# Two cross attention layers: the softmax maximum is subtracted by VectorE instead of inside ScalarE's exponential

## The chip, the core and the metric

One NeuronCore of a Trainium2 chip runs the whole kernel. The metric is the time of the device in microseconds (us), from launch to the end of the program. The engines are TensorE (PE in the profile), VectorE (DVE), ScalarE (ACT), GpSimd (POOL) and SyncE (SP), which only issues DMAs here. Each engine executes its own instructions in order and waits on semaphores for the others.

## The reference

x has shape (2, 2048, 512), the context (2, 77, 512), the mask (2, 2048, 77). Both layers attend from x to the 77 keys of the context; all in float32.

```python
def _L0_xattn_ref(x, y, mask, Wq, bq, Wk, bk, Wv, bv):      # one head
    q = jnp.einsum('bsd,ed->bse', x, Wq) + bq
    k = jnp.einsum('btd,ed->bte', y, Wk) + bk
    v = jnp.einsum('btd,ed->bte', y, Wv) + bv
    scores = jnp.where(mask == 0, NEG, jnp.einsum('bsd,btd->bst', q, k))
    attn = jax.nn.softmax(scores, axis=-1)
    return jnp.einsum('bst,btd->bsd', attn, v) + x

def _L1_xattn_ref(query, key_value, ...):                   # 16 heads of 32
    Q, K, V = ...          # projections with bias, split into heads
    scores = jnp.einsum('bhqd,bhkd->bhqk', Q, K) / np.sqrt(D_K)
    attn = jax.nn.softmax(scores, axis=-1)
    context = jnp.einsum('bhqk,bhkd->bhqd', attn, V)        # heads joined again
    x = context @ W_o.T + b_o + query
    mu, var = mean(x), mean(square(x - mu))
    return (x - mu) / jnp.sqrt(var + LN_EPS) * ln_gamma + ln_beta

x = _L0_xattn_ref(x, ctx_1024, ...); x = _L1_xattn_ref(x, ctx_1024, ...)
```

## The kernel before

Everything that depends only on the context is computed first, during the first 44 us: keys and values of both layers, and products of weights that let layer 0's value and output projections be folded into layer 1's query (u_a, u_b) and output (v0_a, v0_b).

Then the 4096 rows of x are worked through in 8 **blocks** of 512 rows, each of 4 tiles of 128 rows. A block has 4 **units**; a unit k is one group of four heads, with g = k % 4 its place in the block b = k // 4. For each unit PE makes the scores of four heads over the four tiles (`scores`, line 921, into the PSUM banks ps_s, 128 rows x 4 tiles x 77 keys a head), transposes the probabilities (`transposes`, line 932, into ps_t), multiplies them by the values (`context`, line 947, into ps_pv), and makes the next unit's query (`query`, line 907, into ps_q). Between these stand shares of the previous block's output projection (`output`, line 972, into ps_out), and in g == 0 the next block's layer 0 scores (`layer0`, line 868). The softmax of layer 0 runs on DVE and ACT in g == 1, and its result is transposed by PE in g == 3 (`transpose0`, line 881, into ps_pv).

The order on every engine is written out by hand in functions named `step(i, k)`, one for each engine; nothing schedules it. PE's step k works on the scores of unit k and the transposes and context of unit k-1, and the small steps in it are cut to fit by the tables OUT_AT and OUT_END. One head's softmax of layer 1 passes from engine to engine:

- DVE `largest` (line 668): the negated maximum mx of ps_s over the 77 keys, for four tiles at once (308 elements per partition).
- ACT `exps` (line 488): four exponentials, one a tile, each with its column of mx as bias, from ps_s into prob in SBUF.
- DVE `inverse_sums` (lines 675, 677): the sum and its reciprocal rc.
- POOL `scale_probs` (line 350): prob times rc.
- PE `transposes`, ACT `leave_pt` (line 497): the copy to pt, and PE `context`.

Matrix products are split into a high and a low part that PE takes as float32r. x is rounded to x_h, and POOL makes the rest x_l (`x_rest`, line 329). DVE makes x_h for all blocks but the first (`round_x`, line 564), two chunks of 512 elements in g == 1 and two in g == 2. The context is rounded by ACT to ct_h (line 503), and DVE makes the rest ct_l of unit k-2 in step k (`ct_rest`, line 683). Layer 0's probabilities are rounded by ACT to p0_a (line 453); DVE makes the rest p0_l (line 622). SP then moves parts of both by three DMAs (line 274), for which the last two matmuls of the next query wait.

PE's waits around the change are these:

```python
wait(pe, exp_done, heads(i, k, 0))            # scores: the banks ps_s are read
wait(pe, ctl_ready, CH * blocks(i, b) - 2)    # transpose0: ps_pv is read
wait(pe, y_done, TILES * blocks(i, b) + t)    # output: the bank ps_out is read
```

The layer norm of a block is done a block later: DVE adds x (`residual`, line 693), takes the statistics and the variance (lines 700 to 719), POOL takes the root (line 358), DVE makes the offset nb (line 727), ACT normalises (line 509), POOL applies gamma and beta (lines 366, 368). In g == 0 ACT's `normalise` stands ahead of `round_q` (line 459), which copies the query from PSUM to q for the next scores.

## Time and profile before

| | |
|---|---|
| median of 3 runs | 414.82 us (413.18 to 416.59) |
| the profiled execution | 413.24 us |
| its span, first to last instruction | 411.4 us |
| what lies around the span | 1.8 us |
| granted clock of TensorE | 1.00, the full 2.4 GHz |
| PE, DVE, ACT, POOL busy | 95%, 70%, 64%, 53% of the span |
| longest chain, by engine | PE 83%, DMA 6%, ACT 5%, DVE 3% |

The profile is one execution, and its time is about a microsecond and a half under the median. Engines overlap, so the shares do not add up. Busy times of neighbouring short instructions overlap too: an instruction's own duration includes filling and emptying the engine, and the next one starts before it ends. So in a queue the distance from start to start counts, and for the engine waiting for a result the end counts. A block takes 44.4 us when it is in its regular form, four units of 9.2 to 12.2 us.

### The profile page before, as it was taken

Reading aid. Unit: us, or ns where it says so; the run is one execution under the profiler, and the core shown is the slowest. Engines: PE = TensorE matmul, PEld = TensorE weight load, DVE = VectorE, ACT = ScalarE, POOL = GpSimd, SP = SyncE. Lnnn points to the kernel's source line nnn. Section 1 sums busy time; section 2 is a strip of 40 time slices with the busy share of each in tenths; the row PEclk is TensorE's granted clock in tenths of the full one; section 3 lists DMA queues with packets and bytes.
Section 4 is the critical chain, followed back from the end, with each engine's and each line's share of the span. In section 5 each row is a group of like instructions: output and inputs, shape, how many; then the busy total and the mean of one; then the engine's idle time right before and its main releaser. Section 6 shows DMA issues by size and latency. Waiting matters only on the chain.

```text
span 411.4 us, 12169 instructions
## 1 busy us (share of the span) xinstructions
PE 390.6 (95%) x4968; PEld 295.9 (72%) x4968; DVE 289.6 (70%) x707; ACT 261.4 (64%) x779; POOL 218.3 (53%) x242
## 2 busy tenths in 40 slices
PE   3999999699999999999999999999999999999994
PEld 3896855478777877777768777777777776777663
DVE  0135577558866888669866996688867986657787
ACT  0423777676658675895588665867589558776820
POOL 0310258423547754776537754775477654773541
PEclk9999999999999999999999999999999999999999
DMA  7994104400015210423042401520052301252022
GB/s 249 399 336 143 59 2 134 140 11 2 3 38 190 84 48 2 175 80 104 0 148 82 130 2 40 188 104 28 2 175 83 101 2 31 78 154 79 2 102 102
DMA packets 19229, 39.44 MB, mean 96 GB/s; under 512 B 1865, under 2 KB 5449, under 8 KB 18151
## 3 DMA queue, kind: packets, MB, share of 16 engines
q1 hardware_dynamic: 18599, 37.72, 26.7%
q10 hardware_dynamic: 576, 0.96, 0.7%
q8 instruction: 39, 0.64, 0.6%
q14 instruction: 15, 0.12, 0.1%
HBM read 26.49 MB, written 8.39 MB: 85 GB/s over the span
## 4 chain that ended last, share of the span: by engine, by line
PE 83%; DMA 6%; ACT 5%; DVE 3%; SPq 2%; issue 1%; DVEq 0%
PE ps_q L907 21%; PE ps_out L972 19%; PE ps_t L932 13%; PE ps_s L921 7%; PE ps_pv L947 7%; PE ps_out L868 4%; DMA p_b<-p_l 4%; PE ps_s L844 4%; SPq L274 2%; PE ps_s L990 2%; ACT prob L488 1%; ACT pt L497 1%; PE ps_pv L881 1%; DMA raw<-in_w0k 1%; PE ps_pv L844 1%
## 5 line engine op out<-in xcount | busy, mean ns | idle before, releaser
L350 POOL TENSOR_TENSOR prob<-prob,rc 128x308 f32<-128x308 f32 x128 | 91.2, 719 | 142.1 <-DVE rc L677 141.9
L488 ACT ACTIVATE prob<-ps_s,mx 128x77 f32<-128x77 f32 x512 | 121.7, 323 | 0.7 <-DVE mx L668 0.7
L497 ACT ACTIVATE pt<-ps_t 77x512 f32<-77x512 f32 x128 | 76.2, 596 | 62.2 <-PE ps_t L932 61.5
L675 DVE TENSOR_REDUCE sm<-prob 128x4 f32<-128x308 f32 x128 | 59.5, 465 | 36.5 <-ACT prob L488 36.5
L932 PE MATMUL ps_t<-ident,prob 128*77 128x128 f32 x512 | 79.2, 277 | 2.3 <-ACT pt L497 2.3
L932 PEld LDWEIGHTS ps_t<-ident,prob 128*77 128x77 f32 x512 | 61.7, 147 | 20.4 <-issue 6.3
L668 DVE TENSOR_REDUCE mx<-ps_s 128x4 f32<-128x308 f32 x128 | 54.6, 469 | 25.0 <-PE ps_s L921 24.9
L329 POOL TENSOR_TENSOR x_l<-x_raw,x_h 128x512 fp32r<-128x512 f32 x32 | 44.3, 1389 | 25.5 <-ACT x_h L441 15.3
L907 PE MATMUL ps_q<-x_h,wq_h 128*128 128x512 f32 x128 | 53.5, 418 | 0.0
L907 PE MATMUL ps_q<-x_h,wq_l 128*128 128x512 f32 x128 | 53.1, 415 | 0.0
L921 PEld LDWEIGHTS ps_s<-k1T,q 32*64 32x64 f32 x2048 | 25.8, 130 | 27.5 <-issue 14.7
L972 PE MATMUL ps_out<-wo_h,ct_h 128*128 128x512 f32 x112 | 45.0, 402 | 0.0
L972 PE MATMUL ps_out<-wo_l,ct_h 128*128 128x512 f32 x112 | 44.8, 400 | 0.0
L972 PE MATMUL ps_out<-wo_h,ct_l 128*128 128x512 f32 x112 | 44.7, 399 | 0.0
L503 ACT ACTIVATE ct_h<-ps_pv 128x512 fp32r<-128x512 f32 x32 | 19.2, 599 | 37.7 <-PE ps_pv L947 37.7
L907 PE MATMUL ps_q<-x_l,wq_h 128*128 128x512 f32 x128 | 42.1, 412 | 0.0
L366 POOL TENSOR_TENSOR y<-y,rows_sb 128x512 f32<-128x512 f32 x26 | 33.5, 1287 | 5.5 <-ACT y L509 5.5
L368 POOL TENSOR_TENSOR y<-y,rows_sb 128x512 f32<-128x512 f32 x26 | 33.5, 1288 | 2.0
L947 PE MATMUL ps_pv<-pt,v 77*32 77x512 f32 x256 | 34.0, 602 | 0.3 <-ACT pt L497 0.2
L921 PE MATMUL ps_s<-k1T,q 32*64 32x77 f32 x2048 | 31.1, 238 | 1.5 <-issue 0.7
L907 PEld LDWEIGHTS ps_q<-x_h,wq_l 128*128 128x128 f32 x128 | 24.2, 189 | 3.4 <-issue 0.2
L907 PEld LDWEIGHTS ps_q<-x_h,wq_h 128*128 128x128 f32 x128 | 24.2, 189 | 3.3 <-issue 0.3
(114 smaller groups left out, 592.7 us busy)
## 6 DMA issues: line engine op xcount, KB each, us to landing
x_raw<-in_xT SPq DMA_DIRECT2D x8, 1024.0 KB, 6.1
y<-in_x SPq DMA_DIRECT2D x28, 256.0 KB, 2.7
out<-y SPq DMA_DIRECT2D x28, 256.0 KB, 2.0
p_b<-p_a SPq DMA_DIRECT2D x8, 154.0 KB
mask_sb<-in_mask SPq DMA_DIRECT2D x7, 154.0 KB, 5.5
raw<-in_w0k SPq DMA_DIRECT2D x2, 512.0 KB, 6.8
raw<-in_w0q SPq DMA_DIRECT2D x2, 512.0 KB, 10.3
raw<-in_w0v SPq DMA_DIRECT2D x1, 1024.0 KB, 12.5
```

The costliest lines, as they stand in the source:

```text
L329: nc.gpsimd.tensor_tensor(x_l[:, b % 2, c], x_raw[:, c], f32(x_h[:, b % 2, c]), ALU.subtract).then_inc(xl_ready, 1)
L350: nc.gpsimd.tensor_tensor(ap, ap, wide(rc[:, k % 2, h], KEYS), ALU.mult).then_inc(prob_done, 1)
L366: nc.gpsimd.tensor_tensor(y[:, t], y[:, t], rows_sb[:, 0], ALU.mult).then_inc(gamma_done, 1)
L488: e = nc.scalar.activation(prob[:, k % 2, h, t], ps_s[:, h, t * KEYS:(t + 1) * KEYS], ACT.Exp, bias=mx[:, k % 2, h, t:t + 1])
L497: nc.scalar.activation(pt[:, h], ps_t[0:KEYS, :], ACT.Copy).then_inc(pt_ready, 1)
L668: nc.vector.reduce_max(mx[:, k % 2, h], ps_s[:, h, 0:TILES * KEYS].rearrange("p (t k) -> p t k", k=KEYS), AX_X, negate=True).then_inc(max_ ...
L675: nc.vector.reduce_sum(sm[:, k % 2, h], prob[:, k % 2, h], AX_X).then_inc(sum_done, 1)
L907: mm = nc.tensor.matmul(ps_q[:], w, v, start=(m == 0), stop=(m == QUERY - 1))
L921: mm = nc.tensor.matmul(ps_s[r:r + P // 2, h, t * KEYS:(t + 1) * KEYS], q[rows_of, k % 2, t * P + r:t * P + r + P // 2], k1T[rows_of, g, b ...
L932: mm = nc.tensor.transpose(ps_t[0:KEYS, t * P:(t + 1) * P], prob[:, k % 2, h, t], ident[:])
L947: mm = nc.tensor.matmul(ps_pv[rows_of, :], v1[:, b % 2, own], pt[:, h], start=True, stop=True)
L972: mm = nc.tensor.matmul(ps_out[:], w, v, start=(m == 0), stop=(m == OUTPUT - 1))
```

## The change

It changes what three engines do in each head of layer 1, and where x is rounded. DVE gets a new step `shift`: it reads the scores from ps_s, adds the negated maximum and writes prob. ACT's exponential then works in place on prob, one instruction for the head's four tiles. Since the exponential no longer reads ps_s, PE's scores and its last output matmuls wait for `shift_done` in place of `exp_done`. `round_x` moves from DVE to ACT, in other places of the step.

```diff
@@ -163,7 +163,7 @@
         q_ready, exp_done, pt_ready, cth_ready = sem("q_ready"), sem("exp_done"), sem("pt_ready"), sem("cth_ready")
         xh_ready, exp0_done, p0h_ready, z_done = sem("xh_ready"), sem("exp0_done"), sem("p0h_ready"), sem("z_done")
 
-        max_done, sum_done, rcp_done = sem("max_done"), sem("sum_done"), sem("rcp_done")
+        max_done, shift_done, sum_done, rcp_done = sem("max_done"), sem("shift_done"), sem("sum_done"), sem("rcp_done")
         ctl_ready, y_done, bn_done, nb_done = sem("ctl_ready"), sem("y_done"), sem("bn_done"), sem("nb_done")
         last_gamma_done, last_beta_done = sem("last_gamma_done"), sem("last_beta_done")
         last_mv_done, last_ve_done, last_rs_done = sem("last_mv_done"), sem("last_ve_done"), sem("last_rs_done")
@@ -434,11 +434,14 @@
                     src = banks[c // 2][:, 0:2 * BATCH * KEYS].rearrange("p (e k) -> p e k", e=2)[:, c % 2]
                     nc.scalar.activation(to[:, c], src, ACT.Identity, bias=bias[:, c:c + 1], scale=scale).then_inc(ready, 1)
 
-            def round_first_x():
-
-                act.wait_ge(ld_xT, 16)
-                for c in range(CH):
-                    nc.scalar.activation(x_h[:, 0, c], x_raw[:, c], ACT.Copy).then_inc(xh_ready, 1)
+            def round_x(i, b, first, last):
+
+                if not block_exists(i, b):
+                    return
+                wait(act, ld_xT, 16 * (blocks(i, b) + 1))
+                wait(act, q_done, CH * blocks(i, b - 1))
+                for c in range(first, last):
+                    nc.scalar.activation(x_h[:, b % 2, c], x_raw[:, c], ACT.Copy).then_inc(xh_ready, 1)
 
             def exp0(i, b):
                 if not block_exists(i, b):
@@ -461,7 +464,7 @@
 
             act.wait_ge(ld_cols, 16)
             leave(bank[1:3], mm_k0T, k0T, cols_sb[:, 1], k0T_ready)
-            round_first_x()
+            round_x(0, 0, 0, CH)
             leave(bank[5:7], mm_v0T, v0T, cols_sb[:, 2], v0T_ready)
             exp0(0, 0)
             act.wait_ge(ld_w1q, 16)
@@ -483,10 +486,8 @@
             def exps(i, k, h):
                 if not unit_exists(i, k):
                     return
-                wait(act, max_done, heads(i, k, h) + 1)
-                for t in range(TILES):
-                    e = nc.scalar.activation(prob[:, k % 2, h, t], ps_s[:, h, t * KEYS:(t + 1) * KEYS], ACT.Exp, bias=mx[:, k % 2, h, t:t + 1])
-                e.then_inc(exp_done, 1)
+                wait(act, shift_done, heads(i, k, h) + 1)
+                nc.scalar.activation(prob[:, k % 2, h], prob[:, k % 2, h], ACT.Exp).then_inc(exp_done, 1)
 
             def leave_pt(i, k, h):
                 if not unit_exists(i, k):
@@ -523,14 +524,22 @@
                     round_p0(i, b + 1)
                 leave_pt(i, k - 1, 1)
                 exps(i, k, 1)
+                if g == 1:
+                    round_x(i, b + 1, 0, 1)
                 leave_pt(i, k - 1, 2)
                 exps(i, k, 2)
+                if g == 1:
+                    round_x(i, b + 1, 1, 2)
+                if g == 2:
+                    round_x(i, b + 1, 2, 3)
                 if g == 3:
                     normalise(i, b - 1, 0)
                 leave_pt(i, k - 1, 3)
                 exps(i, k, 3)
                 if g == 1:
                     exp0(i, b + 1)
+                if g == 2:
+                    round_x(i, b + 1, 3, CH)
                 if g == 3:
                     normalise(i, b - 1, 1)
                 if k == UNITS:
@@ -554,15 +563,6 @@
 
         @block.vector
         def _(dve):
-            def round_x(i, b, first, last):
-
-                if not block_exists(i, b):
-                    return
-                wait(dve, ld_xT, 16 * (blocks(i, b) + 1))
-                wait(dve, q_done, CH * blocks(i, b - 1))
-                for c in range(first, last):
-                    nc.vector.tensor_copy(x_h[:, b % 2, c], x_raw[:, c]).then_inc(xh_ready, 1)
-
             def layer0_leave(i, b):
 
                 if not block_exists(i, b):
@@ -668,6 +668,14 @@
                 nc.vector.reduce_max(mx[:, k % 2, h], ps_s[:, h, 0:TILES * KEYS].rearrange("p (t k) -> p t k", k=KEYS),
                                      AX_X, negate=True).then_inc(max_done, 1)
 
+            def shift(i, k, h):
+
+                if not unit_exists(i, k):
+                    return
+                wait(dve, max_done, heads(i, k, h) + 1)
+                nc.vector.tensor_tensor(prob[:, k % 2, h], ps_s[:, h, 0:TILES * KEYS].rearrange("p (t k) -> p t k", k=KEYS),
+                                        wide(mx[:, k % 2, h], KEYS), ALU.add).then_inc(shift_done, 1)
+
             def inverse_sums(i, k, h):
                 if not unit_exists(i, k):
                     return
@@ -733,9 +741,13 @@
                     residual(i, b - 1, 2)
                 largest(i, k, 0)
                 largest(i, k, 1)
+                shift(i, k, 0)
+                shift(i, k, 1)
                 ct_rest(i, k - 2)
                 largest(i, k, 2)
                 largest(i, k, 3)
+                shift(i, k, 2)
+                shift(i, k, 3)
                 if g == 3:
                     p0_rest(i, b + 1)
                 if k == UNITS:
@@ -770,10 +782,7 @@
                     residual(i, b - 1, 1)
                     statistics(i, b - 1, 1)
                 inverse_sums(i, k, 2)
-                if g == 1:
-                    round_x(i, b + 1, 0, 2)
                 if g == 2:
-                    round_x(i, b + 1, 2, CH)
                     variance(i, b - 1, 0)
                 inverse_sums(i, k, 3)
                 if type(i) is int and k == 1:
@@ -913,7 +922,7 @@
                     return
                 b, g = k // CH, k % CH
                 wait(pe, q_ready, units(i, k) + 1)
-                wait(pe, exp_done, heads(i, k, 0))
+                wait(pe, shift_done, heads(i, k, 0))
                 for t in range(TILES):
                     for r in range(0, P, P // 2):
                         for h in range(GROUP_HEADS):
@@ -977,7 +986,7 @@
 
                 own = slice(t * P, (t + 1) * P)
                 if first == 0:
-                    wait(pe, exp_done, GROUP_HEADS * (UNITS - 1) + t + 1)
+                    wait(pe, shift_done, GROUP_HEADS * (UNITS - 1) + t + 1)
                 else:
                     wait(pe, last_added, t + 1)
                     wait(pe, ctl_ready, CH * LAST + (last - 3) // 3 + 1)
```

On DVE in g == 3 (y is the output row, mx the maxima, ct the context's rest, p_l the rest of layer 0's probabilities) there stood before:

```order
L693 TENSOR_TENSOR y<-ps_out,y 128x512 [waits ld_x2,out_done]
L668 TENSOR_REDUCE mx<-ps_s 128x4 [waits s_done] x2
L683 TENSOR_TENSOR ct_l<-ps_pv,ct_h 128x512 [waits cth_ready]
L668 TENSOR_REDUCE mx<-ps_s 128x4 [waits s_done] x2
L622 TENSOR_TENSOR p_l<-ps_pv,p_a 77x512 [waits p0h_ready]
L675 TENSOR_REDUCE sm<-prob 128x4 [waits exp_done]
```

and with the change:

```order
L701 TENSOR_TENSOR y<-ps_out,y 128x512 [waits ld_x2,out_done]
L668 TENSOR_REDUCE mx<-ps_s 128x4 [waits s_done] x2
L676 TENSOR_TENSOR prob<-ps_s,mx 128x308 [waits max_done] x2
L691 TENSOR_TENSOR ct_l<-ps_pv,ct_h 128x512 [waits cth_ready]
L668 TENSOR_REDUCE mx<-ps_s 128x4 [waits s_done] x2
L676 TENSOR_TENSOR prob<-ps_s,mx 128x308 [waits max_done] x2
L622 TENSOR_TENSOR p_l<-ps_pv,p_a 77x512 [waits p0h_ready]
```

Two shifts stand between the second maximum and ct_l, four ahead of p_l.

On DVE in g == 0, from the first maximum's neighbour ct_l to nb, the offset of the layer norm, there stood before:

```order
L683 TENSOR_TENSOR ct_l<-ps_pv,ct_h 128x512 [waits cth_ready]
L668 TENSOR_REDUCE mx<-ps_s 128x4 [waits s_done] x2
L709 TENSOR_TENSOR both<-bn 128x6 [waits bn_done]
L710 TENSOR_TENSOR diff<-bn 128x2
L712 TENSOR_SCALAR within<-both 128x2 [waits both_done]
L715 SCALAR_TENSOR_TENSOR between<-diff 128x2 [waits diff_done]
L719 TENSOR_TENSOR ve<-within,between 128x2 [waits between_done,within_done]
L675 TENSOR_REDUCE sm<-prob 128x4 [waits exp_done]
L677 RECIPROCAL rc<-sm 128x4 [waits sum_done]
L727 SCALAR_TENSOR_TENSOR nb<-both,rs 128x2 [waits rs_done]
```

and with the change (two maxima and two shifts stand ahead of its first row):

```order
L676 TENSOR_TENSOR prob<-ps_s,mx 128x308 [waits max_done] x2
L691 TENSOR_TENSOR ct_l<-ps_pv,ct_h 128x512 [waits cth_ready]
L668 TENSOR_REDUCE mx<-ps_s 128x4 [waits s_done] x2
L676 TENSOR_TENSOR prob<-ps_s,mx 128x308 [waits max_done] x2
L717 TENSOR_TENSOR both<-bn 128x6 [waits bn_done]
L718 TENSOR_TENSOR diff<-bn 128x2
L720 TENSOR_SCALAR within<-both 128x2 [waits both_done]
L723 SCALAR_TENSOR_TENSOR between<-diff 128x2 [waits diff_done]
L727 TENSOR_TENSOR ve<-within,between 128x2 [waits between_done,within_done]
L683 TENSOR_REDUCE sm<-prob 128x4 [waits exp_done]
L685 RECIPROCAL rc<-sm 128x4 [waits sum_done]
L735 SCALAR_TENSOR_TENSOR nb<-both,rs 128x2 [waits rs_done]
```

The offset has moved back by four shifts.

On ACT in g == 1, from the pt copy of head 2 (its neighbours are the exponentials of layer 1 and, in m, of layer 0), there stood before:

```order
L488 ACTIVATE prob<-ps_s,mx 128x77 x3
L497 ACTIVATE pt<-ps_t 77x512 [waits t_done]
L488 ACTIVATE prob<-ps_s,mx 128x77 [waits max_done]
L488 ACTIVATE prob<-ps_s,mx 128x77 x3
L497 ACTIVATE pt<-ps_t 77x512 [waits t_done]
L488 ACTIVATE prob<-ps_s,mx 128x77 [waits max_done]
L488 ACTIVATE prob<-ps_s,mx 128x77 x3
L447 ACTIVATE m<-m 128x308 [waits sub0_done]
L459 ACTIVATE q<-ps_q,cols_sb 128x512 [waits q_done]
```

and with the change, from the rounding ahead of the same copy on:

```order
L444 ACTIVATE x_h<-x_raw 128x512 [waits q_done,ld_xT]
L498 ACTIVATE pt<-ps_t 77x512 [waits t_done]
L490 ACTIVATE prob<-prob 128x308 [waits shift_done]
L444 ACTIVATE x_h<-x_raw 128x512 [waits q_done,ld_xT]
L498 ACTIVATE pt<-ps_t 77x512 [waits t_done]
L490 ACTIVATE prob<-prob 128x308 [waits shift_done]
L450 ACTIVATE m<-m 128x308 [waits sub0_done]
L462 ACTIVATE q<-ps_q,cols_sb 128x512 [waits q_done]
```

Each group of four exponentials is one instruction, and two roundings of x stand behind the exponentials of heads 1 and 2, ahead of the next pt copies.

## Rows read from the trace of the kernel before

**Rows 1.** The page, busy us (share of the span) and instructions of each engine.
```profile
PE 390.6 (95%) x4968; PEld 295.9 (72%) x4968; DVE 289.6 (70%) x707; ACT 261.4 (64%) x779; POOL 218.3 (53%) x242
```

**Rows 2.** Waits: engine, line, waited for: us in total, times, longest.
```profile
ACT pt L497 <- PE ps_t L932: 61.5, 103, 2.3
...
PE ps_t L932 <- ACT pt L497: 2.3, 3, 0.8
```

**Rows 3.** Timeline of PE, unit g == 3: start us, us, instruction, shapes, count.
```profile
206.50 0.41 PE L972 MATMUL ps_out<-wo_h,ct_h 128*128 128x512 f32 x1
206.75 0.39 PE L972 MATMUL ps_out<-wo_h,ct_l 128*128 128x512 f32 x1
207.25 0.63 PE L881 MATMUL ps_pv<-ident,m 128*77 128x128 f32 x4
```

**Rows 4.** Timeline of DVE, the same unit; idle time before and releaser in brackets.
```profile
205.64 0.86 DVE L668 TENSOR_REDUCE mx<-ps_s 128x4 f32<-128x308 f32 x2 [0.55 <-PE ps_s L921]
206.42 0.68 DVE L683 TENSOR_TENSOR ct_l<-ps_pv,ct_h 128x512 fp32r<-128x512 f32 x1
207.01 0.85 DVE L668 TENSOR_REDUCE mx<-ps_s 128x4 f32<-128x308 f32 x2
208.54 0.69 DVE L622 TENSOR_TENSOR p_l<-ps_pv,p_a 77x512 fp32r<-77x512 f32 x1 [0.68 <-ACT p_a L453]
```

**Rows 5.** Timelines of PE and DVE, first and last of the seven blocks.
```profile
73.69 0.63 PE L881 MATMUL ps_pv<-ident,m 128*77 128x128 f32 x4 [1.05 <-DVE ct_l L683]
...
339.96 0.68 DVE L683 TENSOR_TENSOR ct_l<-ps_pv,ct_h 128x512 fp32r<-128x512 f32 x1
...
340.79 0.63 PE L881 MATMUL ps_pv<-ident,m 128*77 128x128 f32 x4
```

**Rows 6.** Chain that ended last, one block earlier: start us, us, what.
```profile
164.04 0.82 SPq L274
...
165.65 4.22 DMA p_b<-p_l
```

**Rows 7.** Groups by line: busy us, mean ns | idle before.
```profile
L488 ACT ACTIVATE prob<-ps_s,mx 128x77 f32<-128x77 f32 x512 | 121.7, 323 | 0.7 <-DVE mx L668 0.7
...
L564 DVE CAST x_h<-x_raw 128x512 fp32r<-128x512 f32 x28 | 14.1, 545 | 0.0
...
L447 ACT ACTIVATE m<-m 128x308 f32<-128x308 f32 x8 | 3.8, 469 | 4.6 <-DVE m L605 4.6
...
L573 DVE TENSOR_TENSOR m<-ps_out,c 128x308 f32<-128x308 f32 x8 | 3.8, 479 | 7.7 <-PE ps_out L868 7.2
...
L441 ACT ACTIVATE x_h<-x_raw 128x512 fp32r<-128x512 f32 x4 | 2.2, 617 | 1.9 <-DMA x_raw<-in_xT 1.9
```

**Rows 8.** Line 709 (ns min/median/max), then timelines, unit g == 0.
```profile
L709 DVE TENSOR_TENSOR both<-bn x13: 134/895/1258, 111.6 to 376.8; 128x6 f32<-128x6 f32 x13
...
218.65 1.29 POOL L368 TENSOR_TENSOR y<-y,rows_sb 128x512 f32<-128x512 f32 x1
...
219.08 0.88 DVE L709 TENSOR_TENSOR both<-bn 128x6 f32<-128x6 f32 x1
...
222.56 0.16 DVE L727 SCALAR_TENSOR_TENSOR nb<-both,rs 128x2 f32<-128x2 f32 x1 [1.47 <-POOL rs L358]
...
222.63 0.95 ACT L488 ACTIVATE prob<-ps_s,mx 128x77 f32<-128x77 f32 x4
...
223.46 0.82 ACT L509 ACTIVATE y<-y,nb,rs 128x512 f32<-128x512 f32 x1
...
224.17 0.69 ACT L459 ACTIVATE q<-ps_q,cols_sb 128x512 f32<-128x512 f32 x1
...
225.17 0.95 PE L921 MATMUL ps_s<-k1T,q 32*64 32x77 f32 x64
```

**Rows 9.** Timelines of DVE and PE, unit g == 1.
```profile
188.76 0.69 DVE L693 TENSOR_TENSOR y<-ps_out,y 128x512 f32<-128x512 f32 x1 [0.25 <-issue]
...
190.01 0.39 PE L972 MATMUL ps_out<-v_a,p_a 128*128 128x512 f32 x1
```

## The prediction

> **What bounds the kernel now.** I read the busy shares first [rows 1]. The reader is to see that PE is at 95% and nothing else is above 70%. In the list of waits PE's largest entry for another engine, once the weights are loaded, is 2.3 us behind ACT's pt over the whole program, while ACT waits 61.5 us for PE [rows 2]. So there is little idle time on PE to win back, and what counts is whether PE is made to wait anywhere. I therefore went along PE's timeline looking for matmuls that already start just when something arrives. There is one such place in every block, in the third unit of four (g == 3): transpose0, line 881. Its matmul starts at 207.25 [rows 3], and the DVE instruction it waits for, ct_l, starts at 206.42 and takes 0.68, so it ends at 207.10 [rows 4]. That leaves 0.15 us. The same 0.15 stands in all seven blocks that have this step: the first is at 73.69, where the row itself names ct_l as releaser, and the last has ct_l ending at 340.64 and the transpose at 340.79 [rows 5]. A chance meeting would vary; a constant distance says that ct_l releases PE each time. PE's own previous matmul started at 206.75, and the one before it at 206.50, so at that pace PE would have been there about 0.25 us earlier [rows 3]. The place is on the path with no slack at all.
>
> Behind it hangs a second chain: transpose0, p_a on ACT, DMA issues on SP of 0.8 us each, a 4.22 us DMA, and then PE's last two matmuls of the query [rows 6]. All of that starts from transpose0, so whatever delays transpose0 moves both PE and this chain by the same amount.
>
> **The change, part by part.**
>
> *ACT.* Removed: 512 exponentials. Four of them take 0.95 us from the first start to the last end [rows 8]; the group's sum is 121.7 us [rows 7]. Added: 128 exponentials of 308 elements in place from SBUF. The nearest row is the mask softmax's own one, 0.469 us each [rows 7]: 128 x 0.469 = 60 us. Added too: 28 roundings of x, as the four first ones on ACT, 2.2 / 4 = 0.56 us each in sum and up to 0.6: 16 to 17 us. ACT goes from 261 to about 217 us. Since PE's largest wait for ACT was 2.3 us, that frees an engine that was not the limit, and I credit nothing.
>
> *The roundings' own place.* They stand where ACT waits for PE anyway (before the pt copies of heads 2 and 3), and x_raw has been in SBUF since the layer 0 matmuls of the unit before. I cost them at nothing; that holds as long as ACT's idle time before pt, 61.5 us in all against 17 us of roundings, covers them [rows 2].
>
> *DVE.* Removed: 28 casts, 14.1 us [rows 7]. Added: 128 shifts. Each reads PSUM and a small operand and writes SBUF; the nearest row is line 573, 3.8 us for 8, so 0.48 us a piece [rows 7]. From start to start such 308-element instructions take 0.39 to 0.40 (two reductions span 0.86, each 0.47 long [rows 4]). So 128 x 0.48 = 61 us is added, and DVE goes from 290 to about 337 us, 82% of the span. That is below PE's share, but DVE is in order, and the shifts stand at the head of each unit.
>
> *The term that decides.* In each unit two shifts now stand between the second maximum and ct_rest. So in g == 3 ct_l comes 2 x 0.40 = 0.80 us later, and with it transpose0, PE behind it, p_a and the DMA chain. Seven blocks: 7 x 0.80 = 5.6 us. Nothing gives this back: PE was already arriving 0.25 us early, and the DMA chain starts from the same event. From below, the pitch of a shift could be 0.39; from above 0.48, its whole duration: 5.5 to 6.7 us.
>
> *The low part of p0.* p0_rest now stands behind all four shifts, 1.6 us. DVE was idle from about 207.8 to 208.54 before it, waiting for p_a [rows 4]; p_a itself is now 0.8 later. 207.8 + 1.6 = 209.4 against p_a at 209.3: 0.1 us late, and SP reaches the issue that needs p_l only 0.1 us after that, since p_l ended at 209.23 and SP's first issue occupied it until about 209.35; the one in the block before is at 164.04 with 0.82 [rows 6]. Cost zero; if a shift took 0.48 start to start it would be 0.2 to 0.3 a block, 2 us in all.
>
> *Unit g == 0, the offset nb.* ACT waits there for nb, and round_q, which the next scores need, is queued behind that wait. DVE's path to nb is 1.6 us longer. But its instruction at 219.08, six elements per partition, took 0.88 us, ending just after POOL's instruction at 218.65 + 1.29 [rows 8]. The same form takes as little as 0.134 elsewhere [rows 8]: it is held while POOL works. 1.6 us later POOL is through, so about 0.75 us of the 1.6 is absorbed and nb comes 0.85 us later, at about 223.6 for a normalise that began at 223.46 [rows 8]. q then ends at 225.0, and the scores start at 225.17 without it being late. Cost zero; if nothing is absorbed, 0.4 to 0.5 us in five blocks, 2.3 us.
>
> The Trainium skill, page "SBUF — State Buffer", section "Who interferes with whom", says that a DVE instruction with two SBUF inputs contends with a GpSimd one that reads SBUF, and the loser is blocked for the whole instruction. The 0.88 us row agrees. By that rule the shift, with only one input in SBUF, is not held, which fits line 573, of the same kind, with a mean of 0.479 [rows 7]; were it held, every unit's shifts could wait for POOL, and the time would be that of the second rival below.
>
> *Unit g == 1, y of the first tile.* The next output tile's first matmul, at 190.01, needs y, ended at 189.45 [rows 9]; with the 0.15 us between releaser and matmul the slack is 0.4 us here and 0.6 to 1.0 in the other blocks. DVE is 1.6 us later, less what POOL used to cost it in front (two instructions again with two SBUF inputs), 0.7 to 0.9 us net. That is at most 0.5 us late in the tightest block and in time in the loosest; I put in 0.2 us for all blocks together, with 0 and 4.5 us (nothing absorbed in any block) as ends.
>
> **Sum.** 5.6 + 0.2 = 5.8 us on the profiled execution's 413.24 us: 419.0. That execution was a quick one; on the median of the runs, 414.82, the same addition gives 420.6. I predict 420.5.
>
> **Rivals.**
> *Hidden after all, no measurable change.* Change of this kernel by about 1% (4.1 us) is what a measurement can tell. For it: ACT is relieved by 44 us; if PE's whole 2.3 us behind pt went [rows 2], and about 1 us in small waits for q, 5.8 - 3.3 = 2.5 us would be left: 417.3. Against: those waits are mostly the latency of a pt copy between two neighbouring transposes, which a shorter exponential does not shorten. A faster result is its extension: the 0.95 us groups of exponentials, halved, would have to be what holds back q at the start of every unit, 31 times 0.2 us or more, 6 us, which would cancel the 5.8 and leave 414.8, and pass 1% faster only from some 0.33 us a unit on. The timeline shows scores starting on PE's own context matmuls in most units, so it has little room. Chance of the first 0.22, of the extension going over 1% 0.03.
> *DVE becomes the second limit.* All small slacks are overrun because nothing is absorbed: 5.6 + 2.3 + 4.5 + 2 = 14.4 us, 429 us. For it: in g == 1 DVE runs without idle time from its first maximum to the first y already. Against: the casts go out of exactly these two units, 1.2 us each. Half of it on top of the 5.6, some 424 to 425, is more likely than the whole. Chance 0.2.
> *The change does not do what it says,* a single long exponential costing as much as four short: excluded by the 0.469 us row.
>
> **Chances.** Forecast (418 to 423) 0.55; hidden 0.22; faster 0.03; DVE limit 0.2. The range 416.5 to 426 leaves out the lower half of the hidden case and the upper third of the DVE case, about 0.2 together. Slower by over 1% is above 419.0: all of the DVE case, nearly all of the forecast: 0.72. Within 1%: 0.25. Faster 0.03.
>
> **What the profile after should show.** transpose0 in g == 3 still 0.15 us behind ct_l, with PE idle before it by about 1 us instead of 0.25; the block 45.2 us long instead of 44.4; the DMA chain unchanged in length; DVE near 337 and ACT near 217 us; scores not waiting for q in g == 0. I am wrong if a shift costs other than 0.40 us in DVE's queue, if new gaps of PE appear ahead of the first matmul of an output tile, or if PE gains something in units where I see it saturated.

## The result, and the profile after

The changed kernel takes 420.5 us (median of 4 runs, 419.09 to 421.94) against 414.81 for the kernel before on the same chip: a ratio of 1.0136, with a 95% interval of 1.0081 to 1.0192. It is slower by 1.4%, or 5.7 us; 420.5 was forecast. The profiled execution took 420.0 us, with a span of 418.2 and a mean granted clock of 0.999.

The busy times of the page, to be laid beside [rows 1], show what the change does to the engines:

```profile
PE 390.8 (93%) x4968; PEld 295.4 (71%) x4968; DVE 311.8 (75%) x807; ACT 218.2 (52%) x423; POOL 214.5 (51%) x242
```

PE does the same work as before in a longer span, so the loss is idle time of PE. ACT lost 43 us and DVE gained 22. The waits of the whole program say whose work PE now stands still for (columns as in [rows 2]):

```profile
PE ps_pv L890 <- DVE ct_l L691: 7.2, 7, 1.8
PEld ps_q L916 <- DMA p_b<-p_l: 4.1, 6, 1.7
...
ACT y L510 <- DVE nb L735: 2.5, 5, 0.5
...
PE ps_t L941 <- ACT pt L498: 2.3, 3, 0.8
...
PEld ps_out L981 <- DVE y L701: 1.2, 4, 0.4
```

The first line is new in this size. Before, the same wait stood in the list once with 1.1 us, the one at 73.69 in [rows 5]; now it comes seven times. PE's 2.3 us behind pt are what they were in [rows 2]: a shorter exponential took nothing off them. The DMA wait is also the same, 4.1 us in six places (before: 4.1 in six).

DVE's timeline in the unit g == 3 of the same block as [rows 4]:

```profile
207.93 0.86 DVE L668 TENSOR_REDUCE mx<-ps_s 128x4 f32<-128x308 f32 x2 [1.19 <-PE ps_s L930]
208.71 0.85 DVE L676 TENSOR_TENSOR prob<-ps_s,mx 128x308 f32<-128x308 f32 x2
209.48 0.68 DVE L691 TENSOR_TENSOR ct_l<-ps_pv,ct_h 128x512 fp32r<-128x512 f32 x1
...
210.85 0.85 DVE L676 TENSOR_TENSOR prob<-ps_s,mx 128x308 f32<-128x308 f32 x2
211.62 0.68 DVE L622 TENSOR_TENSOR p_l<-ps_pv,p_a 77x512 fp32r<-77x512 f32 x1
```

and PE's there, as in [rows 3]:

```profile
209.02 0.40 PE L981 MATMUL ps_out<-wo_h,ct_l 128*128 128x512 f32 x1
210.31 0.63 PE L890 MATMUL ps_pv<-ident,m 128*77 128x128 f32 x4 [0.89 <-DVE ct_l L691]
```

The two shifts take 209.48 - 208.71 = 0.77 us from first start to the start of ct_l. ct_l ends at 209.48 + 0.68 = 210.16, and transpose0 starts 0.15 us later, the same 0.15 as before. PE's previous matmul started at 209.02; before, 0.50 us passed between these two starts [rows 3], now 1.29. DVE itself waited 1.19 us for the scores just before its first maximum, so it was not short of time; the order of its instructions made ct_l late.

The chain that ended last, in the block before that (164 us, as [rows 6]), runs through exactly these instructions:

```profile
162.41 0.87 DVE mx L668 x2
163.28 0.77 DVE prob L676 x2
164.05 0.61 DVE ct_l L691
164.66 0.14 issue
164.79 0.65 PE ps_pv L890 x4
...
167.70 4.22 DMA p_b<-p_l
```

The reader is to see that `DVE prob L676 x2`, the two shifts, stands in the chain with its full 0.77 us, and that what follows transpose0 has kept its length, down to the DMA's 4.22 us [rows 6].

To see where the 6.8 us between the two profiled executions lie, I took from PE's timeline the start of each unit's scores and added the distances by g. The last column runs to the end of the span, so a row adds up to the span:

| us | until the first scores | g == 0 (8) | g == 1 (8) | g == 2 (8) | g == 3 (7) | after the last scores |
|---|---|---|---|---|---|---|
| before | 43.80 | 72.24 | 95.62 | 89.83 | 79.46 | 30.50 |
| after | 43.29 | 73.05 | 96.97 | 89.83 | 84.41 | 30.66 |
| difference | -0.51 | +0.81 | +1.35 | 0 | **+4.95** | +0.16 |

The units g == 3 hold 4.95 us of it, 0.52 to 0.87 in each of the seven. Units g == 2, in which four shifts also stand and nothing urgent comes behind them, lost nothing. Of the +0.81 and +1.35 a large part is pauses of PE for which the profile names no releaser; they are taken apart below.

The new group of ACT (columns as in [rows 7]):

```profile
L490 ACT ACTIVATE prob<-prob 128x308 f32<-128x308 f32 x128 | 57.6, 452 | 4.7 <-DVE prob L676 1.7
```

### The profile page after: what moved, and what is told of

The parts are those of the page before. It is cut to its first block, busy times and chain, and to the rows that moved or that the text cites. A ratio compares the mean times of both kernels' runs of the same rounds, so it can differ in the third digit from the quotient of the medians.

```text
span 418.2 us, 11925 instructions
## 1 busy us (share of the span) xinstructions
PE 390.8 (93%) x4968; PEld 295.4 (71%) x4968; DVE 311.8 (75%) x807; ACT 218.2 (52%) x423; POOL 214.5 (51%) x242
## 4 chain that ended last, share of the span: by engine, by line
PE 80%; DVE 7%; DMA 6%; SPq 2%; issue 1%; POOL 1%; ACT 1%; DVEq 0%
PE ps_q L916 22%; PE ps_out L981 18%; PE ps_t L941 12%; PE ps_pv L956 7%; PE ps_s L930 7%; PE ps_out L877 4%; DMA p_b<-p_l 4%; PE ps_s L853 4%; DVE mx L668 2%; SPq L274 2%; DVE prob L676 2%; DMA raw<-in_w0k 1%; PE ps_pv L890 1%; DVE ct_l L691 1%; PE ps_s L999 1%
## 5 line engine op out<-in xcount | busy, mean ns | idle before, releaser
L490 ACT ACTIVATE prob<-prob 128x308 f32<-128x308 f32 x128 | 57.6, 452 | 4.7 <-DVE prob L676 1.7
L676 DVE TENSOR_TENSOR prob<-ps_s,mx 128x308 f32<-128x308 f32 x128 | 54.6, 467 | 0.0
L329 POOL TENSOR_TENSOR x_l<-x_raw,x_h 128x512 fp32r<-128x512 f32 x32 | 40.7, 1278 | 15.1 <-ACT x_h L444 15.1
```

The costliest lines, as they stand in the source:

```text
L329: nc.gpsimd.tensor_tensor(x_l[:, b % 2, c], x_raw[:, c], f32(x_h[:, b % 2, c]), ALU.subtract).then_inc(xl_ready, 1)
L490: nc.scalar.activation(prob[:, k % 2, h], prob[:, k % 2, h], ACT.Exp).then_inc(exp_done, 1)
L676: nc.vector.tensor_tensor(prob[:, k % 2, h], ps_s[:, h, 0:TILES * KEYS].rearrange("p (t k) -> p t k", k=KEYS), wide(mx[:, k % 2, h], KEYS) ...
```

## The experiments

Times are medians; each ratio is against the kernel before, run on the same chip, with its 95% interval. Kernels whose name begins with a are made from the changed kernel, those with b from the kernel before.

**ct_l late, without any shift.** In the kernel before, ct_rest goes behind all four maxima, in every unit; no work is added.

```diff
                 largest(i, k, 1)
-                ct_rest(i, k - 2)
                 largest(i, k, 2)
                 largest(i, k, 3)
+                ct_rest(i, k - 2)
```

> The kernel before, with one line moved: in every unit ct_rest stands behind all four maxima, not behind two. No work is added. Theory 1 (ct_l releases transpose0 in g == 3, and what is put ahead of it is paid in full): ct_l comes 2 x 0.39 = 0.78 us later, transpose0 still 0.15 us behind it, each of the seven g == 3 units 0.75 to 0.8 us longer, 5.3 us in all, about 420. Rival 2 (the loss of the change is VectorE's added load, 55 us of shifts): the load is the same as before, so the time stays at 414.8 within 1 us.

Measured: 421.85 us, ratio 1.0179 (1.0131 to 1.0226). DVE's and PE's timelines at 164 us:

```profile
164.53 1.63 DVE L668 TENSOR_REDUCE mx<-ps_s 128x4 f32<-128x308 f32 x4 [0.57 <-PE ps_s L921]
166.08 0.68 DVE L683 TENSOR_TENSOR ct_l<-ps_pv,ct_h 128x512 fp32r<-128x512 f32 x1
...
166.90 0.63 PE L881 MATMUL ps_pv<-ident,m 128*77 128x128 f32 x4 [0.88 <-DVE ct_l L683]
```

Two maxima ahead of ct_l do what two shifts do: PE waits 0.88 us (after: 0.89), and the list of waits has 7.1 us in seven places (after: 7.2 in seven). Six of the units g == 3 are 0.74 to 1.01 us longer than before (after: 0.52 to 0.87). The first is 2.14 us longer, which brings the sum to 86.66 us. In it the granted clock of TensorE was 0.50, which is 1.2 GHz, from 75.6 to 82.4 us; PE had stood still for 1.82 us behind ct_l until 74.67. The row gives the busy time of PE, PEld, DVE, ACT and POOL in this stretch, then the clock, the DMA share and GB/s:

```profile
75.60:82.40 6.80, 6.03 (x20) 4.70 (x19) 2.55 (x7) 3.23 (x11) 1.67 (x3) 0.50 0.53 174
```

A slowdown of the size of the change's comes from this one order, with DVE's work as it was. The clock is not what makes it: the profile of the changed kernel has no such stretch until its last 1.1 us, and has lost its 4.95 us in g == 3 all the same. It can add to it, though. Of the executions of the four kernels with a late ct_l (the changed one, this one and two below), 14 of 17 had a mean granted clock of 0.994 or less, against 14 of 83 in the other experiments; how much of the medians that makes is not separated here.

**The shifts kept, ct_l on time.** In the changed kernel, ct_rest goes back behind the second maximum, ahead of the shifts.

```diff
                 largest(i, k, 1)
+                ct_rest(i, k - 2)
                 shift(i, k, 0)
                 shift(i, k, 1)
-                ct_rest(i, k - 2)
                 largest(i, k, 2)
```

> The changed kernel, with ct_rest ahead of the first two shifts, behind two maxima as before the change; p0_rest still behind all four shifts. Theory 1 in its simplest form: the g == 3 units lose their 0.7 us, 5 us in all, 415.5. Theory 1 with the second chain counted: ct_l and transpose0 are on time again, but p_a is then ready at 2.9 us after VectorE's first maximum and p_l starts only 3.7 to 3.8 us after it, so p_l is 0.8 us late, SP's issue of its DMAs is 0.7 us late, and PE waits that long for p_b<-p_l in place of ct_l: the unit stays about 0.5 to 0.7 us long, 419 to 420. Rival 2 (VectorE's load): no change, 420.5, with PE's losses spread over the units.

Measured: 413.24 us, ratio 0.9972 (0.9946 to 0.9999). All 128 shifts are there and the loss is gone; the units g == 3 take 77.88 us. DVE and PE at 161 us:

```profile
161.19 0.86 DVE L668 TENSOR_REDUCE mx<-ps_s 128x4 f32<-128x308 f32 x2 [1.19 <-PE ps_s L930]
161.97 0.68 DVE L691 TENSOR_TENSOR ct_l<-ps_pv,ct_h 128x512 fp32r<-128x512 f32 x1
...
162.80 0.63 PE L890 MATMUL ps_pv<-ident,m 128*77 128x128 f32 x4
```

ct_l ends at 162.65 and transpose0 follows after 0.15 us, where it stands in the kernel before: 2.6 us after the scores began. Yet the units g == 3 are 1.6 us shorter in sum than before. The difference is at the block's end, and the DMA is one part of it. The issues on SP and the weight load that waits for them:

```profile
164.09 0.82 SPq L274 DMA_DIRECT2D p_b<-p_a  x1
165.59 0.71 SPq L274 DMA_DIRECT2D p_a<-p_l  x1
166.34 0.79 SPq L274 DMA_DIRECT2D p_b<-p_l  x1
167.24 0.46 SPq L246 DMA_DIRECT2D x_raw<-in_xT  x1
...
169.72 0.19 PEld L916 LDWEIGHTS ps_q<-p_a,u_a 128*128 128x128 f32 x1 [0.29 <-DMA p_b<-p_l]
```

p_l is now late, so the issue that needs it starts at 165.59, 0.68 us after the first is through; before, the three followed each other without a gap, the third at 165.65 [rows 6]. In this block both kernels have transpose0 at the same time (162.80, before 162.75). The last DMA is issued 0.69 us later than before and lands 0.19 us earlier: 3.3 us after its issue, not 4.22. So a late p_l costs nothing by itself, and the expectation that counted this DMA as one fixed length was wrong. The other part is on ACT and shows three experiments on, in the kernel before with p_l late.

**p_l on time as well.** To the edit above is added that p0_rest goes ahead of shifts 2 and 3.

```diff
                 largest(i, k, 3)
+                if g == 3:
+                    p0_rest(i, b + 1)
                 shift(i, k, 2)
                 shift(i, k, 3)
-                if g == 3:
-                    p0_rest(i, b + 1)
```

> The changed kernel, with ct_rest ahead of the first two shifts and p0_rest ahead of the last two. Theory 1 with the second chain: both releases are on time, the g == 3 units are back at 11.3 to 11.4 us, 5 us less than the changed kernel, 415.5; what is left over the kernel before is the loss in g == 1, about 1 us. Rival 2 (VectorE's load): no change, 420.5, since every shift is still there.

Measured: 414.55 us, ratio 0.999 (0.9964 to 1.0015), the kernel before to within what can be told. g == 3 takes 79.04 us, and the wait for the DMA is back at 4.1 us in six places, from 3.1 in seven: p_l on time is 1.2 us worse in these units than p_l late. With ct_l and p_l both on time, the whole of the shifts and the whole of ACT's relief together leave the time where it was.

**Only p_l on time.** The same edit on the changed kernel, with ct_rest left where the change has it.

```diff
                 largest(i, k, 3)
+                if g == 3:
+                    p0_rest(i, b + 1)
                 shift(i, k, 2)
                 shift(i, k, 3)
-                if g == 3:
-                    p0_rest(i, b + 1)
```

> The changed kernel, with p0_rest ahead of the last two shifts and ct_rest left behind the first two. Theory 1 with the second chain: p_l was not late in the changed kernel, since p_a is late by the same 0.77 us as ct_l, so nothing is won: 420 to 421, g == 3 units 12.0 to 12.2 us. The rival that the loss comes over p_l and the DMA alone (theory 3): 415.5, as the four shifts ahead of it are then two.

Measured: 420.21 us, ratio 1.0132 (1.0088 to 1.0176); g == 3 takes 84.69 us against 84.41 in the changed kernel. Nothing of the loss comes from p_l.

**p_l late in the kernel before.** To test the DMA's part by itself, p0_rest goes behind the first sum and the statistics of tile 2.

```diff
                 largest(i, k, 3)
-                if g == 3:
-                    p0_rest(i, b + 1)
...
                 if g == 3:
                     statistics(i, b - 1, 2)
+                    p0_rest(i, b + 1)
```

> The kernel before, with p0_rest alone moved back in g == 3, behind the first head's sum and one statistics instruction, so that p_l is ready some 0.5 us later. Simple chain: the last two moves are issued 0.4 us later, and TensorE's last query matmuls wait that much longer for p_b<-p_l: g == 3 at 11.7 us, 2.5 to 3 us in all, 417.5. The other reading, from a run in which p_l came 0.7 us later and the unit was still shorter: moves issued apart land sooner after their issue than moves issued back to back, and g == 3 is at 11.15 to 11.3 us, 413.9 to 414.8.

Measured: 414.59 us, ratio 1.0001 (0.9975 to 1.0027). SP and the weight loads at 165 us, then ACT and PE at the block's end:

```profile
164.61 0.82 SPq L274 DMA_DIRECT2D p_b<-p_a  x1
165.72 0.71 SPq L274 DMA_DIRECT2D p_a<-p_l  x1
166.48 0.79 SPq L274 DMA_DIRECT2D p_b<-p_l  x1
...
169.99 0.19 PEld L906 LDWEIGHTS ps_q<-p_a,u_a 128*128 128x128 f32 x1
...
170.54 0.85 ACT L509 ACTIVATE y<-y,nb,rs 128x512 f32<-128x512 f32 x1
171.24 0.71 ACT L459 ACTIVATE q<-ps_q,cols_sb 128x512 f32<-128x512 f32 x1
...
172.01 0.95 PE L920 MATMUL ps_s<-k1T,q 32*64 32x77 f32 x64 [0.17 <-ACT q L459]
```

The load for u_a carries no wait any more: the DMA was down by then, at most 3.5 us after its issue. Over the program the weight loads' wait for it falls from 4.1 us in six places to 1.7 in one. Yet the units g == 3 gained only 0.5 us: six of the seven now last 11.27 to 11.29 us, which is also what the three shortest lasted before. What holds them there is ACT, where q stands behind the exponentials and the normalisation without any idle time, and PE waits 0.17 us for q. In the kernel with shifts and ct_l on time, the same q waits for PE instead:

```profile
170.48 0.69 ACT L462 ACTIVATE q<-ps_q,cols_sb 128x512 f32<-128x512 f32 x1 [0.56 <-PE ps_q L916]
```

and its units last 11.05 to 11.17 us although their weight load still waits 0.2 to 0.3 us for the DMA in five of seven. So at this place the shorter exponential does reach PE once ct_l is on time. Units g == 0 and g == 1 gave back more than the 0.5 us in this profile, and the time did not move.

**The load behind the DMA held back.** In the kernel before, SP waits until the three DMAs have landed before it issues the next block's x, a load of 1024 KB (the same wait, for 96, stands ahead of the first such load and is left out here).

```diff
                 stack_probs(0, b)
+                if b < BLOCKS:
+                    sp.wait_ge(p0_stacked, 48 * (b + 1))
                 next_inputs(0, b)
```

> The kernel before, with SP waiting until the three moves of p0 have landed before it issues the next load of x, 1 MB, which it issued right behind them. Theory 4 (the last move lands late because its 2 KB packets share the DMA engines with the load's 8 KB packets): p_b<-p_l lands 0.5 to 1 us earlier than 4.2 us after its issue, and PE's wait for it, 0.13 to 0.3 us a block, goes: 1 to 2 us in all, 413 to 414. Against it: the load lands some 3 us later, and layer0 in g == 0 may then wait for x. Rival (the 4.2 us are a fixed latency of the DMA): nothing changes, or a loss where x is late.

Measured: 414.69 us, ratio 0.9993 (0.997 to 1.0015). SP and the weight loads:

```profile
165.50 0.79 SPq L274 DMA_DIRECT2D p_b<-p_l  x1
168.93 0.34 SPq L246 DMA_DIRECT2D x_raw<-in_xT  x1
...
169.26 0.19 PEld L910 LDWEIGHTS ps_q<-p_a,u_a 128*128 128x128 f32 x1
```

The issues follow each other as closely as before, but the landing releases SP 3.4 us after the third issue instead of 4.22, and the weight load no longer waits. So 0.8 us of the 4.22 go with the load that is issued 0.9 us behind it. The Trainium skill, page "DMA: Bandwidth & Descriptors", section "Two DMAs through the same engine are not ordered", says that within one queue of one DMA engine descriptors start in order but are pipelined. A load behind could by that be under way before the small one is done, which would fit these 0.8 us; no run here shows that it is the cause. The units g == 3 gained 1.2 us (78.30), 0.7 of it in the first; the other six are at 11.26 to 11.29 us, where PE again waits for q. It did not reach the time either. In the profile, an execution of 416.27 us, units g == 1 are 3.2 us longer; 1.42 of that is one pause of PE without a releaser, in the unit that took 13.84 us instead of 12.4.

**ct_l first of all.** In the kernel before, ct_rest in g == 3 goes ahead of both maxima.

```diff
+                if g == 3:
+                    ct_rest(i, k - 2)
                 largest(i, k, 0)
                 largest(i, k, 1)
-                ct_rest(i, k - 2)
+                if g != 3:
+                    ct_rest(i, k - 2)
```

> The kernel before, with ct_rest ahead of all four maxima in g == 3 only. Theory 1: transpose0 was already waiting 0.25 us for ct_l in the kernel before; now ct_l ends about 206.1 where it ended at 207.10, PE arrives first and is not held: each of seven g == 3 units 0.25 us shorter, 1.8 us in all, about 413.0. Rival: the 0.15 us between ct_l and transpose0 and the 0.25 us ahead are PE's own turn-round, no wait, and nothing changes: 414.8.

Measured: 413.49 us, ratio 0.997 (0.9937 to 1.0004). The units g == 3 fall to 76.86 us, 2.6 less than before, so the place was on the path in the kernel before too. In the profile the units k = 4 and k = 16 took 10.77 and 10.65 us instead of 9.22, which eats the gain. In k = 4 the granted clock was 0.50 from 82.2 to 85.6 us; PE had stood still for 2.18 us behind the DMA until 80.04 and was busy from then on. k = 16 is taken up below.

**The roundings alone.** In the kernel before, only the change's move of round_x from DVE to ACT: the first pair of lines below is in ACT's step, the rest in DVE's. ACT's three other calls, in g == 1 and g == 2, and the function itself are left out.

```diff
+                if g == 1:
+                    round_x(i, b + 1, 0, 1)
...
-                if g == 1:
-                    round_x(i, b + 1, 0, 2)
                 if g == 2:
-                    round_x(i, b + 1, 2, CH)
                     variance(i, b - 1, 0)
```

> The kernel before, with the rounding of x alone moved to ScalarE, in the places where the change puts it. Theory 1: VectorE has slack in g == 3 already (0.55 us idle ahead of the maxima), so ct_l does not move: 414.8, within 1 us; the copies of pt behind a rounding come 0.2 to 0.3 us later at most, which nothing on TensorE waits for. Rival: the roundings on ScalarE delay pt, and part of the change's loss in g == 1 is theirs: g == 1 units 0.1 to 0.3 us longer, 416.

Measured: 415.65 us, ratio 1.0014 (0.999 to 1.0038). g == 3 takes 79.69 us (before: 79.46), g == 1 96.04 (95.62). That part of the change costs nothing that can be told and gives nothing either.

**The shifts, with the roundings left on DVE.** The opposite edit on the changed kernel: round_x goes out of ACT's step (left out here) and back into the DVE steps that it had before.

```diff
                 inverse_sums(i, k, 2)
+                if g == 1:
+                    round_x(i, b + 1, 0, 2)
                 if g == 2:
+                    round_x(i, b + 1, 2, CH)
                     variance(i, b - 1, 0)
```

> The changed kernel, with the rounding of x back on VectorE where it stood before the change. Theory 1: VectorE in g == 2 had about 0.3 us to spare ahead of the next scores; with two casts of 0.6 us back in it the residual and the maxima of g == 3 start 0.6 to 0.9 us later and ct_l with them, so g == 3 gets 0.6 us longer again, and g == 1 loses a little in y: about 4 to 5 us more than the changed kernel, 425. Rival: where x is rounded does not matter (ScalarE's and VectorE's idle time cover it either way): 420.5.

Measured: 424.58 us, ratio 1.024 (1.0198 to 1.0282), some 4 us slower than the changed kernel. DVE at 163 us:

```profile
162.82 0.68 DVE L702 TENSOR_TENSOR y<-ps_out,y 128x512 f32<-128x512 f32 x1
163.43 0.85 DVE L669 TENSOR_REDUCE mx<-ps_s 128x4 f32<-128x308 f32 x2
...
164.97 0.67 DVE L692 TENSOR_TENSOR ct_l<-ps_pv,ct_h 128x512 fp32r<-128x512 f32 x1
```

Here the first maximum starts with no idle time, straight behind y, 1.6 us after the scores began; in the changed kernel DVE had waited 1.19 us and started 1.0 us after them. ct_l ends 3.8 us after the scores instead of 3.2, and g == 3 takes 87.41 us. This is the second rival of the prediction, DVE as a limit, at the 424 to 425 us of its milder form. The move of the roundings kept the changed kernel out of it, and could do so because it empties DVE in the very two units ahead of g == 3.

**y earlier in g == 1.** To the second experiment is added that tile 0's residual goes ahead of the second sum.

```diff
+                if g == 1 and b <= LAST:
+                    residual(i, b - 1, 0)
                 inverse_sums(i, k, 1)
                 if k == UNITS - 1:
                     last_gamma(2, 1)
-                if g == 1 and b <= LAST:
-                    residual(i, b - 1, 0)
```

> The changed kernel with ct_rest ahead of the shifts, and the first tile's residual in g == 1 ahead of the second head's sum, 0.6 us earlier. Theory 1 for g == 1: the 0.1 to 0.2 us by which these units were longer than before are TensorE's wait for y; they go, 1 us in all less than with ct_rest alone moved, 412.3. Rival: the g == 1 units are long for another reason (pauses without a releaser) and stay at 12.3 to 12.8 us, 413.2.

Measured: 412.64 us, ratio 0.9971 (0.9944 to 0.9998). PE's weight loads no longer wait for y at all (1.8 us in five places without this edit), and g == 1 goes from 97.23 to 96.71 us: half a microsecond, while the kernel before has 95.62. The rest of what g == 1 lost isn't y: 0.55 of the 1.09 us is one pause without a releaser at 53 us, 1.29 us long here and 0.74 before. In the time the edit can't be told; the ratio was 0.9972 without it.

**The three orders together.** In the changed kernel: ct_rest first in g == 3 and ahead of the shifts elsewhere, y early, p_l left late.

```diff
+                if g == 3:
+                    ct_rest(i, k - 2)
                 largest(i, k, 0)
                 largest(i, k, 1)
+                if g != 3:
+                    ct_rest(i, k - 2)
                 shift(i, k, 0)
                 shift(i, k, 1)
-                ct_rest(i, k - 2)
...
+                if g == 1 and b <= LAST:
+                    residual(i, b - 1, 0)
                 inverse_sums(i, k, 1)
...
-                if g == 1 and b <= LAST:
-                    residual(i, b - 1, 0)
```

> The changed kernel with three lines in other places of VectorE's step: ct_rest ahead of the maxima in g == 3 and ahead of the shifts elsewhere, p0_rest behind the shifts, and the first tile's residual in g == 1 ahead of the second head's sum. What the experiments point to so far: g == 3 at 11.0 us or less (11.15 with ct_rest behind two maxima, less 0.25 of TensorE's own wait for it), g == 1 without its 0.1 to 0.2 us of waiting for y: about 2.5 us under the kernel before, 412.3. Rival: units as in the earlier experiments, but pauses of 1 to 1.5 us of TensorE elsewhere, for which no engine is named, take back the gain: 414.

Measured: 410.64 us, ratio 0.9904 (0.987 to 0.9938). It beats the kernel before by 3.8 us and the changed kernel by 2.3%. DVE and PE at 161 us:

```profile
160.84 0.69 DVE L691 TENSOR_TENSOR ct_l<-ps_pv,ct_h 128x512 fp32r<-128x512 f32 x1 [0.96 <-ACT ct_h L504]
...
162.16 0.39 PE L984 MATMUL ps_out<-wo_h,ct_l 128*128 128x512 f32 x1
162.39 0.60 PE L893 MATMUL ps_pv<-ident,m 128*77 128x128 f32 x4
```

ct_l ends at 161.53, 0.86 us ahead of transpose0, which follows PE's previous matmul by 0.23 us. The constant 0.15 us is gone: PE is held by its own work here, as it was nowhere in the two given kernels. In exchange DVE waits for ct_h, 8.1 us in nine places, which costs PE nothing. The units g == 3 take 76.02 us, 3.4 less than before. How much of the gain is the orders' and how much ACT's shorter exponential is not separated: in the kernel before, ct_rest first in g == 3 was tried without the earlier y, at 0.997, and its q still stood on ACT without idle time at the end of six of the seven units, where here it waits for PE in all.

## Why the prediction was right, and where it was not

**The deciding term** was the right mechanism, and is shown from both sides: ct_l late without shifts gives the loss (421.85), the shifts without the late ct_l don't (413.24). Predicted were 7 x 0.80 = 5.6 us; ct_l came 0.77 us later after the scores in all seven units, and the units became 4.95 us longer, 0.71 each. The pitch of a shift was 0.385 us, just below the lower bound of 0.39.

**The predicted waits.** transpose0 stands 0.15 us behind ct_l again, PE idles 0.89 us before it (about 1 was forecast), and the DMA chain kept its length. The block is 45.2 to 45.9 us long, and 46.4 in the one with unit k = 16, for the 45.2 forecast.

**Unit g == 1** is a term that was mis-sized. I put in 0.2 us for all blocks, although the slacks stated with it (0.4 us in one block, 0.6 to 1.0 in the others, against y 0.7 to 0.9 later) already give 0.3 to 0.5 for the one alone. The units took 1.35 more. The wait itself is there, in the same block as [rows 9]; DVE, then the weight load and the matmul:

```profile
191.44 0.68 DVE L701 TENSOR_TENSOR y<-ps_out,y 128x512 f32<-128x512 f32 x1
...
192.17 0.19 PEld L981 LDWEIGHTS ps_out<-v_a,p_a 128*128 128x128 f32 x1 [0.29 <-DVE y L701]
...
192.18 0.51 PE L981 MATMUL ps_out<-v_a,p_a 128*128 128x512 f32 x1
```

but it adds up to 1.2 us on the weight loads in four places, and PE pays less than that: the matmul behind this load started 0.03 us after it would have by PE's own pace, and took 0.51 us instead of the 0.39 in [rows 9], 0.12 more. Four such places make some 0.6 us, an estimate from this one; taking the wait away gave 0.5 us in one profile. Of the rest, 0.28 us is the pause at 52 us, 1.02 us long where it was 0.74, and 0.44 us is a new pause at 321 us, in the unit that grew by 0.65; neither has a releaser. With p_l late in the kernel before, where nothing in g == 1 was changed, these units also add up to 96.70 us, 1.1 more than before.

**Unit g == 0** came out as argued for nb, and for its reason. These rows are of the block at 178 us:

```profile
178.29 0.15 DVE L717 TENSOR_TENSOR both<-bn 128x6 f32<-128x6 f32 x1
...
181.25 0.81 ACT L510 ACTIVATE y<-y,nb,rs 128x512 f32<-128x512 f32 x1 [0.49 <-DVE nb L735]
181.97 0.67 ACT L462 ACTIVATE q<-ps_q,cols_sb 128x512 f32<-128x512 f32 x1
...
182.84 0.95 PE L930 MATMUL ps_s<-k1T,q 32*64 32x77 f32 x64
```

The six-element instruction takes 0.15 us where [rows 8] have 0.88, since POOL is through by then; ACT waits about 0.5 us for nb in five units, and the units g == 0 have the length of before (9.23 us in this one) but for two. The +0.81 of g == 0 is made of other things: 1.15 us in k = 16 and -0.35 in k = 28. In k = 28 PE used to wait 0.27 us for q, which stood behind four exponentials on ACT; behind one it is in time. This is the only unit g == 0 in which ACT's relief reached PE. In k = 16 PE stands still for nothing that the profile shows:

```profile
228.04 0.53 PE L877 MATMUL ps_out<-a,x_raw 128*32 128x77 f32 x18 [0.85 <-issue]
```

A pause of 0.7 to 1.3 us without a releaser stood in every kernel at 52 to 54 us. Unit k = 16 was 1.1 to 1.7 us longer than its 9.23 us also in seven of the eleven experiments: in all five made from the kernel before and in the two with shifts and a late ct_l, but in none of the four with shifts and ct_l ahead of them. My sum had no term for it, and what makes it stays open. The profile of the kernel before, which lacks it, is of an execution 1.6 us faster than the median; since all five kernels made from it show the pause, its slower executions may have it too, and then it is no effect of the change.

**DVE's load** was overestimated: 337 us forecast, 311.8 measured. Two terms of it were off. Shifts back to back overlap, so 128 of them fill 128 x 0.385 = 49 us and not 61. And instructions with two inputs in SBUF were held less: the group of [rows 8], line 709, took 12.5 us before (median 895 ns) and takes 3.0 now:

```profile
L717 DVE TENSOR_TENSOR both<-bn x13: 136/154/319, 112.1 to 384.0; 128x6 f32<-128x6 f32 x13
```

The shift itself was never held, as the prediction had it:

```profile
L676 DVE TENSOR_TENSOR prob<-ps_s,mx x128: 465/467/471, 45.1 to 391.8; 128x308 f32<-128x308 f32 x128
```

465 to 471 ns over 128 of them, whatever POOL did meanwhile. The Trainium skill, page "SBUF — State Buffer", section "Who interferes with whom", says that an instruction with at most one input in SBUF, outside the two-port modes, doesn't contend with GpSimd; the trace agrees.

**ACT** came to 218.2 us with 217 forecast. In the changed kernel the relief gave nothing, as forecast, but for 0.35 us in k = 28. That it frees an engine that was no limit is not true of every place, though: at the end of g == 3 q on ACT held three of the seven units of the kernel before at 11.29 us. The change takes this limit away, and its late ct_l hides that.

**p_l's zero cost** held, by the step that I gave. In the changed kernel p_l starts 0.05 us behind p_a and ends at 212.30, before SP is through with its first issue at 212.41, so its second follows without a gap; putting it ahead of two shifts changed nothing (420.21). What the step took for granted, a DMA of fixed length, is true only while p_l is on time: with ct_l on time and p_l late the issues moved apart, and the last landing came earlier by itself.

So the forecast of 5.8 us met a measured 5.7 in the medians and 6.8 between the two profiles. The g == 3 term was 0.65 us too large, the g == 1 term some 0.4 us too small in what y cost, and some 1.9 us (1.15 + 0.28 + 0.44) in units with pauses without a releaser had no term at all. The mechanism was right; that the totals agree to 0.1 us is luck.

## What to carry to other kernels

Look for a releaser at a constant distance ahead of the instruction it releases: one such place in an otherwise saturated engine's timeline is where an added instruction shows at full price, some 0.71 us in each of seven units here, while for the 114 others of the same kind the profiles show little more than the 0.5 us of y in g == 1. On an engine that works in order, ask of each step what is queued behind it and which other engine waits for that; moving one line (ct_rest) was worth 1.7%, and shifting 50 us of work between the two engines with idle time was worth nothing that can be told with every order kept (0.999). What it freed on ACT showed only after PE's wait in front of it was gone. Before giving back a change that lost, put the urgent instructions ahead of the added ones: with ct_rest and y moved, the changed kernel was 1% faster than the one before.

## What the runs showed of the hardware

- A small DMA between parts of SBUF (52 KB) landed 4.22 us after its issue when a 1024 KB load was issued 0.9 us behind it, and 3.4 to 3.5 us after when the load was held. With a gap of 0.3 to 0.7 us between the issues of the DMAs ahead it also landed in 3.2 to at most 3.5 us, with the load behind it as before. Why a gap ahead has the same effect isn't settled.
- 308-element instructions of DVE from PSUM follow each other at 0.385 us (shifts) and 0.39 us (maxima) while each is shown with 0.467 and 0.470.
- One exponential of 308 elements in place in SBUF took 452 ns on average, against 0.95 us for four of 77 with a bias each [rows 8].
- In five of the thirteen profiles the granted clock of TensorE was 0.50 (1.2 GHz) in one stretch between 73 and 87 us, 3.4 us long in four and 6.8 in one, and 1.00 again until the last microseconds. In the three with a late ct_l PE had just stood still for 1.82 us behind it. Unit k = 4 took 10.77 and 10.73 us with such a stretch in it instead of 9.22.
- The pauses of PE without a releaser, 0.7 to 1.4 us, one to three in a profile, are as large as several of the effects studied here; two profiles can't be compared to better than that without looking at the units one by one.
